# Four rearrangements in a conditioned four-layer kernel: late condition sums, links one slot on, an uneven feed-forward share, and half of a subtraction on another engine

### What does this kernel compute?

```python
# L0: RMS norm scaled by a condition, gated feed-forward, quantised down projection
scale = cond @ norm_w.T + 1.0
h = x * (scale[:, None, :] * rsqrt(mean(x * x) + 1e-6))
val, gate = split(h @ up_w.T, 2)
h = val * gelu(gate)
y = act_quant(h) @ weight_quant(down_w).T + x
# L1: adapter whose weights are made per batch from the condition
Wd_b = Wd + 0.1 * (cond @ Wdd.T + bdd); Wu_b = Wu + 0.1 * (cond @ Wdu.T + bdu)
x1 = y + relu(y @ Wd_b.T + bd) @ Wu_b.T + bu
# L2: layer norm, plus tanh(cond @ lin_w.T + lin_b), times weight, plus bias
# L3: RMS norm with gamma and beta from the condition, attention with 16 heads,
#     then such a norm again and a gated feed-forward of width 2048
x = x + a_alpha * attention(ada_rmsnorm(x, cond, ...))
return x + f_alpha * (silu(n @ gate_w.T) * (n @ hidden_w.T) @ out_w.T + out_b)
```

### What does the change do?

1. The sums of seven conditions (56 small float32 matmuls) stand behind batch 0 of `layer0` instead of ahead of it; their weights are loaded after five pieces of the up weights instead of one, into another buffer. What ScalarE and VectorE derive from them moves into batch 1, slots 1 and 3. At the start VectorE takes the reciprocal and two chunks of the norm ahead of its first weight piece, and alternates the other chunks with the low halves.
2. In the last batch of `layer0` each link of `first_prep` stands one slot later, but for the one that makes the adapter weights on VectorE.
3. `ffn_end` gives each half slot a share of 5 in slots 21 to 63, where both kinds of score tiles are made, and of 4 elsewhere.
4. In step 0, the low halves of the second two key blocks of each head are subtracted by VectorE instead of GpSimd, one slot behind the last tile of the head.

```diff
@@ layer0, loads
-        condw = h[:, 0:8, :]
+        condw = q[:].rearrange("p j s -> p (j s)").bitcast(F32).rearrange("p (i d) -> p i d", i=8)
...
-                    if n == 0:
-                        sp.dma_start(condw[:, 1:8, :], dram["cond_w"][:, 1:8, :]).then_inc(condw_in, 16)
...
+                    if n == RING:
+                        sp.dma_start(condw[:, 1:8, :], dram["cond_w"][:, 1:8, :]).then_inc(condw_in, 16)
@@ layer0, TensorE
+                    if g == 0:
+                        pe.wait_ge(cond_out, 2)
...
-                            if last and j < NJ - 1:
-                                first_prep(j)
+                            if last and j >= 1:
+                                first_prep(j - 1)
...
                 condition(0, 1)
                 pe.wait_ge(consts_set, 5)
                 sum_squares(0)
+                batch(0, False)
                 pe.wait_ge(condw_in, 16)
                 condition(1, 8)
-                batch(0, False)
-                pe.wait_ge(cond_out, 2)
@@ layer0, ScalarE
-                            if last:
-                                first_prep(j)
+                            if last and j >= 1:
+                                first_prep(j - 1)
+                            if b == 1 and j == 1:
+                                other_conditions()
@@ layer0, VectorE
-                    if j == 2:
+                    if j == 1:
                         dve.wait_ge(first_raw_in, 16)
...
+                inverse(0)
+                for c in range(2):
+                    normal_chunk(0, c)
                 piece(0)
-                normalise(0)
-                low_parts(0)
+                for c in range(C):
+                    low_part(0, c)
+                    if c + 2 < C:
+                        normal_chunk(0, c + 2)
...
-                            if last:
-                                first_prep(j)
+                            if last and j >= 1:
+                                first_prep(j - 1)
+                            if b == 1 and j == 3:
+                                other_conditions()
@@ feed-forward share
+def rooms():
+
+    room = [0]
+    for tau in range(2 * NSLOT):
+        room.append(room[-1] + (5 if T_LAG <= tau // 2 < TILES else 4))
+    return room
+
+
+ROOM = rooms()
...
-    return FFN_FIRST + (end - FFN_FIRST) * (tau + 1) // (2 * NSLOT)
+    return FFN_FIRST + (end - FFN_FIRST) * ROOM[tau + 1] // ROOM[-1]
@@ layers123, GpSimd
-                        if 0 <= n < TILES and n % 2 == 1:
+                        if 0 <= n < TILES and n % 2 == 1 and not (b == 0 and n % 4 == 3):
...
@@ layers123, TensorE
-                    pe.wait_ge(p_lo_done, (2 * NH) * b + 2 * h + 2)
+                    for half in (0, 1) if b == 0 else (1,):
+                        wait_p_lo(pe, b, h, half)
@@ layers123, VectorE
+                        for h in range(NH):
+                            if b == 0 and slot == 4 * h + 3 + T_LAG + 1:
+                                dve.wait_ge(p_hi_done, 2 * h + 2)
+                                nc.vector.tensor_tensor(p_lo[:, h % 2, 2:4, :], prob[:, 2:4, :], p_hi[:, h % 2, 2:4, :],
+                                                        ALU.subtract).then_inc(alone_lo[1], 1)
```

More of the change, by code:

```diff
@@ L693, in _, with other_conditions @@
                     piece(n)
[L694 to L702, removed]
+                def other_conditions():
+                    act.wait_ge(cond_done, 2)
+                    nc.scalar.activation(t["cn"][:, CN_LIN:].rearrange("p i c b -> p (i c b)"),
+                                         ps_hy[:, 0, C * NB:8 * C * NB], ACT.Copy).then_inc(cond_out, 1)
+                    act.wait_ge(cond_out, 2)
+                    act.wait_ge(const_in, 80)
+                    for c in range(C):
+                        nc.scalar.activation(t["tar"][:, c, :], t["cn"][:, CN_LIN, c, :], ACT.Tanh,
+                                             bias=t["pvec"][:, PV_LINB, c:c + 1]).then_inc(cond_out, 1)
                 def batch(b, last):
@@ L752, in add_squares, with inverse @@
                     dve.sem_inc(sumsq_ready, 1)
-                def normalise(n):
+                def inverse(n):
                     dve.wait_ge(sqrt_done, n + 1)
@@ L758, in normalise, with normal_chunk, low_part @@
                     dve.wait_ge(rstd_ready, n + 1)
-                    for c in range(C):
[L760 to L763, removed]
+                def normal_chunk(n, c):
+                    nc.vector.scalar_tensor_tensor(out=x_next[:, c, :], in0=x_next[:, c, :],
+                                                   scalar=t["cn"][:, CN_NORM, c, n:n + 1],
+                                                   in1=rstd[:], op0=ALU.mult, op1=ALU.mult).then_inc(hf_done, 1)
+                def normalise(n):
+                    inverse(n)
+                    for c in range(C):
+                        normal_chunk(n, c)
+                def low_part(n, c):
+                    dve.wait_ge(hi_done, C * n + (c + 1))
+                    nc.vector.tensor_tensor(h0_lo[:, c, :], x_next[:, c, :], h0_hi[:, c, :], ALU.subtract)\
+                        .then_inc(h0_ready, 1)
                 def low_parts(n):
                     for c in range(C):
-                        dve.wait_ge(hi_done, C * n + (c + 1))
-                        nc.vector.tensor_tensor(h0_lo[:, c, :], x_next[:, c, :], h0_hi[:, c, :], ALU.subtract)\
-                            .then_inc(h0_ready, 1)
+                        low_part(n, c)
                 def piece(n):
@@ L917, in _ @@
                 dve.wait_ge(derived, 1)
+                inverse(0)
+                for c in range(2):
+                    normal_chunk(0, c)
                 piece(0)
-                normalise(0)
-                low_parts(0)
+                for c in range(C):
+                    low_part(0, c)
+                    if c + 2 < C:
+                        normal_chunk(0, c + 2)
                 for n in range(1, AHEAD):
                     piece(n)
-                dve.wait_ge(cond_out, 2 + C)
@@ L925, in row @@
-                def row(i):
-                    return pv[:, i, :].unsqueeze(2).broadcast_to((P, C, NB))
                 dve.wait_ge(const_in, 80)
[L929 to L938, removed]
@@ L940, in _, with other_conditions, row @@
                 nc.vector.scalar_tensor_tensor(out=t["base"][:], in0=base_b, scalar=0.1, in1=t["base"][:],
                                                op0=ALU.mult, op1=ALU.add).then_inc(derived, 1)
-                dve.wait_ge(derived, 9)
+                def other_conditions():
+                    dve.wait_ge(cond_out, 2 + C)
+                    def row(i):
+                        return pv[:, i, :].unsqueeze(2).broadcast_to((P, C, NB))
+                    dve.wait_ge(const_in, 80)
+                    nc.vector.tensor_tensor(t["w2"][:], pv[:, PV_W, :], pv[:, PV_W, :], ALU.mult).then_inc(derived, 1)
+                    nc.vector.tensor_tensor(t["tar"][:], t["tar"][:], row(PV_B), ALU.add).then_inc(derived, 1)
+                    dve.wait_ge(derived, 4)
+                    nc.vector.tensor_tensor(t["tar"][:], t["tar"][:], row(PV_W), ALU.mult).then_inc(derived, 1)
+                    dve.wait_ge(derived, 5)
+                    nc.vector.tensor_tensor(t["tar"][:], t["tar"][:], row(PV_B), ALU.add).then_inc(derived, 1)
+                    nc.vector.tensor_scalar(cn[:, CN_AA], cn[:, CN_AA], 1.0 / W_SCALE, None, ALU.mult).then_inc(derived, 1)
+                    nc.vector.tensor_tensor(t["outb"][:], cn[:, CN_FA], row(PV_OUTB), ALU.mult).then_inc(derived, 1)
+                    dve.wait_ge(derived, 8)
+                    nc.vector.tensor_copy(t["ident16"][:], t["ident"][:]).then_inc(derived, 1)
+                    dve.wait_ge(derived, 9)
@@ L1251, in layers123 @@
         p_lo_done = sem("p_lo_done")
+        alone_lo = [sem(f"alone_lo{i}") for i in range(2)]
         av_done = sem("av_done")
@@ L1325, in unit_loads, with wait_p_lo @@
             return (16 * (BATCH_UNITS // WRING)) * times + 16 * (n // WRING)
+        def wait_p_lo(eng, b, h, half):
+            if b == 0:
+                eng.wait_ge(alone_lo[half], h + 1)
+            else:
+                eng.wait_ge(p_lo_done, (2 * NH) * (b - 1) + 2 * h + half + 1)
         with nc.Block() as block:
@@ L1503, in step @@
                             nc.gpsimd.tensor_tensor(p_lo[:, h % 2, two, :], prob[:, two, :],
-                                                    p_hi[:, h % 2, two, :], ALU.subtract).then_inc(p_lo_done, 1)
+                                                    p_hi[:, h % 2, two, :], ALU.subtract)\
+                                .then_inc(alone_lo[0] if b == 0 else p_lo_done, 1)
                         if slot in sum_at(b) and not last:
@@ L1789, in exponent @@
                     if not (isinstance(b, int) and b == 0 and h == 0):
-                        act.wait_ge(p_lo_done, (2 * NH) * b + 2 * (h - 1) + kb // 2 + 1)
```

(1 more changed line is left out.)

### What does the profiler show before the change?

One profiled execution on the slowest core, in us unless ns is written; L12 is line 12 of the kernel. 1 busy time (PEld: TensorE's weight loads), 2 busy tenths in 40 slices (PEclk: granted clock), 3 DMA queues, 4 the chain that ended last, 5 costly groups with the idle time before them and its releaser, 6 DMA issues. The chain is left out here.

```text
span 2889.8 us, 44073 instructions
## 1 busy us (share of the span) xinstructions
PE 2728.4 (94%) x17908; PEld 1340.2 (46%) x17938; DVE 1760.7 (61%) x2448; ACT 1338.4 (46%) x1813; POOL 828.3 (29%) x453
## 2 busy tenths in 40 slices
PE   8999999999998878999989989999999999999999
PEld 4444454444444334445445444444444544544544
DVE  5778778778776574663664565466467366466332
ACT  4333333333332384365366267357446536636521
POOL 0400000000001162354165056046236415605511
PEclk9999999999998878999999999999999999999999
DMA  5544444344774503324422621622432352261232
GB/s 205 182 150 165 145 145 159 124 168 161 227 247 119 153 1 95 110 68 123 137 69 88 168 74 67 175 73 80 132 118 74 109 147 68 72 168 66 67 117 88
DMA packets 181578, 354.23 MB, mean 123 GB/s; under 512 B 46592, under 2 KB 104064, under 8 KB 175104
## 3 DMA queue, kind: packets, MB, share of 16 engines
q1 hardware_dynamic: 181376, 351.41, 38.2%
HBM read 280.05 MB, written 54.53 MB: 116 GB/s over the span
## 5 line engine op out<-in xcount | busy, mean ns | idle before, releaser
L1610 PE MATMUL ps_f<-f_hi,ring 128*128 128x512 f16 x2048 | 661.9, 380 | 9.1 <-DVE f_lo L2094 9.1
L1503 POOL TENSOR_TENSOR split_p<-prob,split_p 128x1024 f16<-128x1024 f32 x256 | 544.6, 2130 | 362.1 <-ACT split_p L1800 361.8
L2010 DVE TENSOR_REDUCE q_max<-ps_s 128x1 f32<-128x512 f32 x490 | 333.6, 685 | 132.9 <-PE ps_s L1618 132.0
L543 PE MATMUL ps_u<-h_hi,up_hi 128*128 128x512 f16 x1024 | 390.3, 381 | 11.1 <-DVE h_lo L768 11.0
L1791 ACT ACTIVATE prob<-ps_t 128x512 f32<-128x512 f32 x491 | 287.8, 592 | 230.1 <-PE ps_t L1634 203.4
L544 PE MATMUL ps_u<-h_lo,up_hi 128*128 128x512 f16 x1024 | 390.5, 381 | 0.0
L545 PE MATMUL ps_u<-h_hi,up_lo 128*128 128x512 f16 x1024 | 390.1, 381 | 0.0
L1610 PE MATMUL ps_f<-f_lo,ring 128*128 128x512 f16 x1024 | 388.7, 380 | 0.0
L1488 POOL TENSOR_TENSOR g_lo<-g,g_hi 128x512 f16<-128x512 f32 x128 | 165.4, 1292 | 705.3 <-ACT g_hi L1828 705.3
L1610 PEld LDWEIGHTS ps_f<-f_hi,ring 128*128 128x128 f16 x2048 | 199.3, 98 | 253.9 <-DVE f_lo L2094 13.5
L1610 PE MATMUL ps_f<-g_hi,ring 128*128 128x512 f16 x1024 | 314.3, 379 | 0.0
(11 more groups left out here) (282 smaller groups left out, 4443.3 us busy)
## 6 DMA issues: line engine op xcount, KB each, us to landing
ring<-in_hyper SPq DMA_DIRECT2D x128, 512.0 KB, 4.2
ring<-split_gh SPq DMA_DIRECT2D x128, 512.0 KB, 3.3
ring<-split_attn SPq DMA_DIRECT2D x64, 512.0 KB, 4.2
ring<-split_out SPq DMA_DIRECT2D x64, 512.0 KB, 3.8
qs<-split_p SPq DMA_DIRECT2D x96, 128.0 KB, 4.5
ks<-split_p SPq DMA_DIRECT2D x96, 128.0 KB, 4.6
x_next<-in_x SPq DMA_DIRECT2D x8, 1024.0 KB, 6.9
ring<-in_up SPq DMA_DIRECT2D x16, 512.0 KB, 4.6
```

The source lines that it names most:

```text
L543: nc.tensor.matmul(bank, hi, h0_hi[:, c, :], start=(c == 0), stop=False)
L1503: nc.gpsimd.tensor_tensor(p_lo[:, h % 2, two, :], prob[:, two, :], p_hi[:, h % 2, two, :], ALU.subtract).then_inc(p_lo_done, 1)
L1610: mm = nc.tensor.matmul(ps_f[:, bank, :], lo if term == 2 else hi, r_lo if term == 1 else r_hi, start=(q == 0), stop=(q == count - 1))
L2010: nc.vector.tensor_reduce(q_max[:, gp % 2, qb, r:r + 1], ps, AX.X, ALU.max)\
```

### What were the times without the change?

| what | value |
|---|---|
| median of 3 runs | 2888.15 us (2884.72 to 2892.38) |
| profiled execution: time, span | 2891.64 us, 2889.8 us |
| TensorE matmuls busy | 2728.4 us (94%) |
| VectorE busy | 1760.7 us (61%) |
| ScalarE busy | 1338.4 us (46%) |
| GpSimd busy | 828.3 us (29%) |
| low half of a probability on GpSimd (L1503) | 256 times, 2130 ns each |
| mean granted TensorE clock | 0.977 of full speed |

### Faster or slower?

New time over old: 0.9961, so close to no change.

The changed kernel takes 2878.28 us (median of 5 runs, 2874.29 to 2879.42) against 2889.3 us for the kernel before (median of 5 runs, 2884.72 to 2892.38): a ratio of 0.9961, 95% interval 0.9948 to 0.9974, or 11 us less. The profiled execution has a span of 2877.6 us at a mean granted clock of 0.976.

A forecast was written before the change was run, and what follows sets the result against it. TensorE sets the end, so idle time it loses or gains counts. Start -5, links -4, step 0 -4 and uneven share -1 sum to -14 us, giving 2874 us; range 2862 to 2884 us.

The forecast's parts named there:

- The share: Uneven feed-forward share: shorter slots early and longer ones in the middle; -1 us in all.
- moves waits: Uneven feed-forward share: waits (17.3 us for the maxima) shift without any work being removed; -1 us in all.
- The start: Batches 0 and 1 of `layer0`: first up matmul 4 us earlier, sums moved between the batches; net -5 us.
- higher pace: Start of batch 1: sums, perhaps half of 12.0 us, fill the hole, so it begins faster; within the net -5 us.
- The links: Last batch of `layer0`: one slot later removes a 4.9 us wait, VectorE's reciprocal then waits about 1 us; -4 us.
- Step 0: Step 0: of TensorE's 11.0 us wait for GpSimd, at most an eighth of some 90 us can go; counted -4 us.
- row maxima held back by VectorE: Step 0: VectorE, now waiting for ScalarE as well, might hold back the row maxima; +8 us, outside the sum.

### Why the sum was right and its terms were not

The main cause of the 11 us is the uneven share of the feed-forward. With that share alone the kernel took 2880.54 against 2888.43 us (ratio 0.9975, 0.9966 to 0.9985), 7.2 us less; with all the rest and the even share it took 5.5 us less (ratio 0.9981, 0.9972 to 0.9990). These intervals overlap; that the share is the larger part also rests on TensorE's idle time in the six full steps, which is 60 to 62 us in the three traces with the even share and 46 to 49 us in the three with an uneven one. The range of 2862 to 2884 us, around a forecast of 2874, held the measured 2878.28, but by luck: the forecast put the gain in the wrong places.

- **The share: forecast -1 us, measured -7.** The step that failed was that the share only "moves waits" and is worth nearly nothing. The full steps have few long waits, at fixed slots: TensorE stands in line behind a link that runs through VectorE and ScalarE. The longest of them lie in the middle slots (21 to 63). A longer slot in the middle puts useful matmuls where TensorE would have stood, and this takes idle time away for good. With the share alone, the waits for the root column, a square root on ScalarE for the next norm (slot 29, 10.4 us in six steps), went, and those for negated row maxima fell from 13.8 to 6.2 us, as the one at slot 49 went; waits for row maxima of 8.2 us came, 2.2 us of them in the thinned early slots and some 6 us in the middle. These are the two waits that went, in step 2 of the kernel before, and the three that came, in the same step of the changed kernel:

```profile
1455.30 0.39 PE L1618 MATMUL ps_s<-ks,qs 96*128 96x512 f16 x1 [1.73 <-ACT root_col L1760]
1504.40 0.39 PE L1625 MATMUL ps_s<-ident,neg_max 128*8 128x128 f16 x4 [1.06 <-DVE neg_max L2023]
```

```profile
1421.67 0.39 PE L1659 MATMUL ps_s<-ks,qs 96*128 96x512 f16 x1 [0.44 <-DVE q_max L2052]
1444.06 0.39 PE L1659 MATMUL ps_s<-ks,qs 96*128 96x512 f16 x1 [0.25 <-DVE q_max L2052]
1510.88 0.39 PE L1659 MATMUL ps_s<-ks,qs 96*128 96x512 f16 x1 [0.74 <-DVE q_max L2052]
```

  An undisturbed step shrank from 235.63 to 233.60 us. When the middle slots got the same share at the expense of the last slots only, with the early slots left as they were, the gain was 6.9 us, so the thinner beginning is not what brings it. Thinner last slots come with both shares and were not tried alone; but the waits that went lie in the middle.

- **Part of it was given back by the clock.** Of 18 full steps in the traces of the three kernels with an uneven share (the changed one, the share alone, and the one that takes from the last slots only), 13 hold a stretch at the low clock. Twelve of these steps are 1.3 to 1.8 us longer than the undisturbed ones of their kernel, and one is 0.2 us longer. In the three kernels with the even share such a stretch behind the same wait is in 5 of 18. By these counts the uneven kernels have some 2.7 more such stretches in six steps, which is an estimated 4 us; 12.2 less 4 us is near the 7.2 us measured. In the changed kernel it comes right behind a wait of 2.24 us. The timeline of TensorE there, and the table of a stretch behind it:

```profile
1488.55 0.38 PE L1701 MATMUL ps_s<-ident,on_lo 128*128 128x128 f16 x4 [2.24 <-DVE x_next L2014]
1488.77 0.38 PE L1659 MATMUL ps_s<-ks,qs 96*128 96x512 f16 x1
1488.98 0.38 PE L1651 MATMUL ps_f<-f_hi,ring 128*128 128x512 f16 x1
...
1490.38 0.63 PE L1651 MATMUL ps_f<-f_hi,ring 128*128 128x512 f16 x1
1490.81 0.63 PE L1651 MATMUL ps_f<-f_lo,ring 128*128 128x512 f16 x1
```

```profile
core 0: us, PE busy (x) PEld busy (x) DVE busy (x) ACT busy (x) POOL busy (x), PEclk, DMA share, GB/s
1490.00:1493.00 3.00, 3.00 (x9) 1.12 (x8) 2.49 (x7) 0.60 (x1) 0.00 (x0) 0.55 0.00 0
1493.00:1496.00 3.00, 3.00 (x15) 1.36 (x14) 2.21 (x5) 2.24 (x4) 0.51 (x1) 1.00 0.54 171
```

  TensorE is fully busy in both stretches and does 9 matmuls in the first and 15 in the second, because the granted clock (`PEclk`) is 0.55 and then 1.00. The starts are 0.43 us apart instead of 0.21. The Trainium skill, page "TensorE: Matmul & The Clock Gate", section "Wait — 56ns, not 53.3ns?", gives 426.7 and 215.7 ns for back-to-back starts of 512 columns at the two clocks; the trace agrees. Why the uneven kernels dip more often behind a wait that is no longer (2.2 us in two of them, 2.4 us in the third and in those with the even share) stays open.

- **The start: forecast -5 us, the trace shows -3.8, then -2.7.** The first up matmul came at 20.85 us, as forecast (21), and the 56 sums took half of their 12.0 us (6.77) once they stood behind a busy stretch, also as forecast; with 6.77 us in a hole of 5.7 us they cost about 1 us. What failed was the "higher pace" for batch 1. The granted clock fell while the sums still ran: it is 0.93 over the stretch that they fill, with TensorE busy in all of it, and 0.50 behind it:

```profile
108.00:114.60 6.60, 6.60 (x57) 6.57 (x57) 5.33 (x7) 3.82 (x6) 6.60 (x3) 0.93 0.99 238
114.60:117.60 3.00, 3.00 (x9) 1.08 (x9) 2.97 (x4) 0.00 (x0) 3.00 (x1) 0.50 1.00 367
```

  The matmuls of batch 1 then ran at the low clock from 114.67 to 120.58 us, 5.9 us long; after the empty hole of the kernel before, they had done so for 3.7 us (118.49 to 122.20), as there more of the low stretch fell into the hole itself (granted clock 0.74 from 112.5 to 118.4 us, with TensorE idle but for 0.3 us). So of 3.8 us 2.7 were left at the maximum of batch 0. In the kernel with all but the share the stretch from the first sum of squares to this maximum is as short (110.25 us, against 110.22 in the changed kernel and 112.2 to 113.6 in the four traces with the old start).

- **The links: forecast -4 us, no gain shown.** The last batch of the first layer took 1.3 us less in the changed kernel than in the one before (121.84 against 123.11 us from maximum to maximum). But in the other three traces with the links where they were, it took 121.35 to 123.40 us, so 1.3 us is within what this stretch varies by; in the second trace with shifted links, that of all but the share, it took 121.20 us. The wait of 4.9 us ahead of the first link did go, and one of 2.2 us for a sum of squares. In their place the changed kernel's TensorE waits 3.9 us for VectorE to clear a down projection's bank, 3.5 us for it to empty a bank of the up projection, and 2.3 us for a link's own addition. VectorE takes its work in order, and the forecast looked only at the one wait that would vanish, and at the last slot. This term was not run by itself.

- **Step 0: forecast -4 us, measured no gain.** With the low halves alone moved to VectorE the kernel took 2890.9 us, a ratio of 1.0005 (0.9996 to 1.0014). TensorE's 11.0 us of waits for GpSimd at the weighted sums became 5.0 us (0.5 for VectorE, 4.5 with no releaser shown), and the subtraction took 1.22 us, as forecast. What failed was to count the wait that ends last as time that can be had: all of TensorE's waits in this step add up to 29.0 us before and after this move. Each head is a ring through TensorE, ScalarE and VectorE. ScalarE was busy 82 of 100 us of this step both before and with the low halves moved, and with those on VectorE its waits for TensorE's score tiles grew from 6.3 to 8.7 us. VectorE, busy some 18 of 20 us in the middle of the step, stood 12.9 us for ScalarE's high halves, and TensorE's waits for row maxima grew from 5.3 to 7.5 us, those for the turned outputs' high halves from nothing to 3.2 us. That the ring explains the missing gain is read from these waits; no run isolates it. The forecast named row maxima held back by VectorE as the way to lose here, but left them out of its sum.

So the total was met by luck: three terms that were too large (start, links and step 0, some 9 us together, if the links are given the 1.3 us of the two traces) and one that was too small (the share, 6 us) largely cancelled: 14 us forecast, 11 measured. Of the 5.5 us that all but the share gave, the traces place 2.7 us at the start; where the rest of it comes from stays open.

### What carries over to other kernels?

Where one engine is busy nearly throughout and filler work is laid between dependent links, look at which slots its remaining waits lie in, and lay more filler there: here this was worth 2 us in each undisturbed step of 235.6 us without any work removed. Add up the idle time by stage first: short waits that come back in every step can hold more than the few long ones. Moving a wait's source to another engine can gain nothing when every engine of the ring is nearly full; count what each of them has left before pricing the wait. And look at what stands next in the list of the engine that a shifted link waits for, as the wait may only change its name.

### What did the runs show of the hardware?

Two things were not expected. While small matmuls (8 columns, float32) filled a hole of TensorE without idle time, the granted clock fell: it was 0.93 over these 6.6 us and 0.50 behind them, and the 512-column matmuls that followed started 0.43 us apart for 5.9 us. And a wait of 2.24 us was followed by a stretch at the low clock (granted 0.55 from 1490 to 1493 us, 1.00 behind it); in the traces of this case such a stretch mostly made a step of 233.60 us 1.3 to 1.8 us longer, and in 5 of 18 steps with an uneven share the same wait was followed by none.
